# Attention stage of a language-model block: value products for four heads at a time, scores in two row halves, and all steps placed by pair of heads

**Profile.** How to read it: one execution, slowest core, us unless ns; L and a number is a source line. 1 busy time by engine, 2 the same in 40 slices (tenths; PEclk the granted TensorE clock), 3 DMA queues, 4 the chain that set the end, 5 groups by cost and what they waited for, 6 DMA issues and landing times. The chain is left out here.

```text
span 1217.3 us, 31984 instructions
## 1 busy us (share of the span) xinstructions
PE 1048.1 (86%) x9912; PEld 744.2 (61%) x9913; DVE 776.0 (64%) x2701; ACT 541.8 (45%) x967; POOL 646.0 (53%) x928
## 2 busy tenths in 40 slices
PE   0796974999999999999999971599999999999995
PEld 0242430555555555655555650489999899998995
DVE  6676766667888888888888743345554455544452
ACT  2464550455555555555555551333343334433341
POOL 6424241345555665555555662256666666666653
PEclk9978685899999999999999995799999999999998
DMA  6678784344444444445544310233322232222322
GB/s 222 203 239 287 254 287 103 90 94 110 106 105 107 107 114 110 96 113 109 111 104 103 84 45 22 68 38 53 48 46 49 48 52 44 46 48 51 51 45 27
DMA packets 151373, 122.95 MB, mean 101 GB/s; under 512 B 52490, under 2 KB 144906, under 8 KB 151117
## 3 DMA queue, kind: packets, MB, share of 16 engines
q1 hardware_dynamic: 132060, 95.23, 30.0%
q0 software_dynamic: 19200, 26.33, 11.8%
HBM read 84.05 MB, written 37.59 MB: 100 GB/s over the span
## 5 line engine op out<-in xcount | busy, mean ns | idle before, releaser
L902 DVE CUSTOM_DVE_ANT_0 junk<-psum,masks 128x384 bf16<-128x384 f32 x512 | 276.8, 550 | 67.5 <-PE psum L1112 62.0
L863 ACT ACTIVATE probs<-psum 128x768 f32<-128x768 f32 x256 | 207.4, 811 | 210.0 <-PE psum L1126 207.9
L1390 ACT ACTIVATE gel<-psum,b_col 128x256 f32<-128x256 f32 x312 | 131.0, 471 | 254.7 <-PE psum L1527 254.7
L1366 POOL DMA_INDIRECT out<-y,dst_row x78 | 158.0, 2025 | 158.4 <-DVE y L1477 139.6
L798 POOL TENSOR_SCALAR_AFFINE_SELECT probs<-probs 128x256 f32<-128x256 f32 x256 | 107.8, 421 | 230.5 <-ACT probs L863 229.2
L1138 PE MATMUL psum<-probs,vs 128*17 128x128 f32 x3072 | 214.7, 275 | 1.9 <-POOL probs L800 1.4
L1527 PE MATMUL psum<-xT_e,w 128*128 128x256 f16 x1872 | 212.5, 274 | 2.8 <-ACT xT_e L1381 2.8
L1542 PE MATMUL psum<-w,h 128*128 x1872 | 210.6, 273 | 0.0
L1527 PEld LDWEIGHTS psum<-xT_e,w 128*128 x1872 | 183.9, 98 | 25.3 <-issue 3.2
L1112 PE MATMUL psum<-ks,qz 112*128 112x384 f16 x512 | 149.3, 341 | 54.6 <-DMA ks<-valid_row 18.8
L1542 PEld LDWEIGHTS psum<-w,h 128*128 128x128 f16 x1872 | 181.6, 98 | 20.4
(11 more groups left out here) (152 smaller groups left out, 1210.1 us busy)
## 6 DMA issues: line engine op xcount, KB each, us to landing
w_in<-w SPq DMA_DIRECT2D x32, 512.0 KB, 5.4
vs<-v_rows SPq DMA_DIRECT2D x32, 408.0 KB, 4.7
ks<-k_stack SPq DMA_DIRECT2D x64, 192.0 KB
ks<-k_stack SPq DMA_DIRECT2D x64, 96.0 KB
v_rows<-v_t SPq DMA_DIRECT2D x8, 544.0 KB, 4.1
pe_xs<-pe_tab SPq DMA_DIRECT2D x32, 128.0 KB, 4.4
h_rows<-h_t SPq DMA_DIRECT2D x32, 128.0 KB, 4.0
q_stack<-qk SPq DMA_DIRECT2D x32, 128.0 KB, 2.2
```

The lines of the kernel that those rows point to most:

```text
L863: a_.activation(probs[:, p % 4, :, :, :].rearrange("p j a t -> p (j a t)"), flat_pt(p), ACT.Exp, scale=SCALE).then_inc(s_exp, 1)
L902: v_.tensor_tensor_reduce(out=junk[:, s % 2, :], in0=psum[:, s % 2, 0:3 * P], in1=masks[:, r, :], scale=1.0, scalar=-3.0e38, op0=ALU.add, ...
L1366: nc.gpsimd.indirect_dma_start(k.out, bass.IndirectOffsetOnAxis(dst_row[:, u, h:h + 1], 0), y[:, u, h, :], None, compute_op=ALU.add).then_ ...
L1390: nc.scalar.activation(gel[:, u % 2, f, :], psum[:, bank, at:at + SLOT], ACT.Gelu_apprx_tanh, bias=k.b1_col[:, bass.ds(e * FC + f, 1)], sc ...
```

**Timings so far.**

| | before |
|---|---|
| time, median of 3 runs | 1217.77 us (1216.8 to 1219.76) |
| the profiled execution's own time | 1219.09 us |
| its span in the profile | 1217.3 us |
| TensorE busy | 1048.1 us, 86% |
| VectorE busy | 776.0 us, 64% |
| ScalarE busy | 541.8 us, 45% |
| GpSimd busy | 646.0 us, 53% |
| granted TensorE clock, mean | 0.935 |

**Task.**

```python
qkv = (layernorm(h) @ Wqkv + bqkv)                 # D 256, H 16, Dh 16, W 128
scores = einsum('bhnqd,bhnkd->bhnqk', qb, kwin) / sqrt(256)   # 128 queries x 384 keys
scores = where(abs(kpos - qpos) <= W and 0 <= kpos < S, scores, -1e30)
out = einsum('bhnqk,bhnkd->bhnqd', softmax(scores), vwin)
h = h + out @ Wout + bout
gate = softmax(layernorm(h) @ Wg + bg)             # top 2 of 8
h = h + sum_e gate_e * (gelu(x @ W1[e] + b1[e]) @ W2[e] + b2[e])
```

**Patch.**

- `values` runs once for four heads (two pairs): 12 products of 17 columns by 128, in four groups of 32 output partitions, in place of 6 products in two such groups. Its semaphore counts quads.
- The query stack is no longer zero-padded. Head 0 of a pair has rows 0 to 47 of keys and queries, head 1 has rows 64 to 111, and the row of maxima is row 48 of each half. A score takes 48 rows in place of 112. The transposed scores of a pair are six products of 49 rows by 128 columns, each head into its own bank, in place of three of 113 rows by 256 columns.
- The zeroing of both stacks at the start of the stage is gone; per tile there is one more DMA for the valid row and one more for the row of maxima.
- The transpose of the maxima goes to bank 7, columns 128 to 255, in place of bank 0.
- Where steps stand among the eight pairs is new on all engines; the projection of a tile comes one tile earlier. The last tiles run through the same loop, with four empty turns.

```diff
+QUADS = H // 4
-ONES_ROW = 112
+HALF = P // 2
+MAX_ROW = 48
@@ attend
-        qz = sb("qz", [P, RING, PAIRS, 2, P], F16)
+        qs = sb("qs", [P, RING, PAIRS, P], F16)
-        probs = sb("probs", [P, 4, 3, 2, P], F32)
+        probs = sb("probs", [P, 4, 2, 3, P], F32)
...
-            for t in range(TILES):
-                step(t // RING, t % RING, t)
+            for t in range(TILES + DRAIN):
+                step(t)
@@ sync
-                sp.dma_start(ks[ONES_ROW:ONES_ROW + 1, u, :, :],
-                             k.valid_row[:, :, bass.ds(at, 3 * P)]).then_inc(s_stack[u], 16)
+                for a in range(2):
+                    sp.dma_start(ks[a * HALF + MAX_ROW:a * HALF + MAX_ROW + 1, u, :, :],
+                                 k.valid_row[:, :, bass.ds(at, 3 * P)]).then_inc(s_stack[u], 16)
@@ gpsimd
-            for u in range(RING):
-                g_.memset(ks[:, u, :, :].rearrange("p q t -> p (q t)").bitcast(F32), 0.0).then_inc(s_zero, 1)
...
+                    if known(t):
+                        select(t, p)
+                    if p == 0 and known(t, -3):
+                        x_lo(*tile(t, -3)[1:])
+                    if p == 3 and known(t, -2):
                         inv_std(t - 2)
+                    if p in (5, 6) and known(t, -4):
+                        scatter(*tile(t, -4), (p - 5,))
@@ scalar
+            def exponent(t, p):
+                wait(act, s_pt, t * PAIRS + p + 1)
+                wait(act, s_pv, t * QUADS + p // 2 - 1)
+                a_.activation(probs[:, p % 4, :, :, :].rearrange("p a j t -> p a (j t)"),
+                              scores_t_banks(p), ACT.Exp, scale=SCALE).then_inc(s_exp, 1)
@@ vector
-            for u in range(RING):
-                v_.memset(qz[:, u, :, :, :].rearrange("p q a t -> p (q a t)").bitcast(F32), 0.0).then_inc(s_zq, 1)
...
+                for p in range(PAIRS):
                     if known(t, 2):
+                        maxima(*tile(t, 2), 2 * p)
+                        maxima(*tile(t, 2), 2 * p + 1)
...
+                    if known(t, -1):
+                        if p == 3:
+                            normalise(t - 1)
+                        if p == 5:
+                            att_lo(t - 1)
@@ tensor
-                nc.tensor.matmul(psum[:, s % 2, 0:3 * P], qz[0:ONES_ROW, u, p, a, :], ks[0:ONES_ROW, u, p, :],
+                rows = slice(a * HALF, a * HALF + MAX_ROW)
+                nc.tensor.matmul(psum[:, s % 2, 0:3 * P], qs[rows, u, p, :], ks[rows, u, p, :],
                                  start=True, stop=True).then_inc(s_sc, 1)
@@ scores_t
                 for j in range(3):
-                    at = (2 + 2 * (p % 2)) * 512 + j * 2 * P
-                    last = nc.tensor.matmul(psum[:, at // 512, at % 512:at % 512 + 2 * P], ks[0:ONES_ROW + 1, u, p, j * P:(j + 1) * P],
-                                            qz[0:ONES_ROW + 1, u, p, :, :], start=True, stop=True)
+                    for a in range(2):
+                        rows = slice(a * HALF, a * HALF + MAX_ROW + 1)
+                        last = nc.tensor.matmul(psum[:, 2 + 2 * (p % 2) + a, j * P:(j + 1) * P], ks[rows, u, p, j * P:(j + 1) * P],
+                                                qs[rows, u, p, :], start=True, stop=True)
@@ values
-                wait(pe, s_sel, (t * PAIRS + p + 1) * 2)
+                wait(pe, s_sel, (t * PAIRS + 2 * q + 2) * 2)
                 for j in range(3):
-                    for a in range(2):
-                        s = 2 * p + a
-                        last = nc.tensor.matmul(psum[32 * (s % 4):32 * (s % 4) + VW, 6, (s // 4) * P:(s // 4 + 1) * P],
-                                                vs[:, u % 2, j, a * PAIRS + p, :], probs[:, p % 4, j, a, :],
+                    for n in range(4):
+                        p, a = 2 * q + n // 2, n % 2
+                        last = nc.tensor.matmul(psum[32 * n:32 * n + VW, 6, q * P:(q + 1) * P],
+                                                vs[:, u % 2, j, a * PAIRS + p, :], probs[:, p % 4, a, j, :],
                                                 start=(j == 0), stop=(j == 2), skip_group_check=True)
@@ the order of TensorE in a tile
+                for p in range(PAIRS):
+                    if known(t):
+                        scores_t(*tile(t), p)
+                    if known(t, 2):
+                        scores(*tile(t, 2), 2 * p)
+                        scores(*tile(t, 2), 2 * p + 1)
+                    if p == 1:
+                        if known(t, -1):
+                            values(*tile(t, -1), QUADS - 1)
+                        if known(t, -4):
+                            rank(t - 4)
                         if known(t, 1):
+                            max_transpose((t + 1) % RING, t + 1)
+                    if p in (3, 5, 7) and known(t):
+                        values(*tile(t), p // 2 - 1)
+                    if p == 3 and known(t, -1):
+                        out_transpose(t - 1)
+                    if p == 4 and known(t, -3):
+                        x_transpose(*tile(t, -3)[1:])
+                    if p == 5 and known(t, -3):
                         gate(t - 3)
+                    if p == 6 and known(t, -1):
+                        att_transpose(t - 1)
                     if p == 7 and known(t, -1):
+                        project(t - 1)
```

More of the change, by code:

```diff
@@ L601 @@
 ROUTE_STEPS = 16
+DRAIN = 4
 def attend(k):
@@ L669, in over_tiles, with known, tile, scores_t_banks @@
         def over_tiles(step):
-            for t in range(TILES):
-                step(t // RING, t % RING, t)
[L674 to L680, removed]
+            for t in range(TILES + DRAIN):
+                step(t)
+        def known(t, n=0):
+            return 0 <= t + n < TILES
+        def tile(t, n=0):
+            return (t + n) // RING, (t + n) % RING, t + n
+        def scores_t_banks(p):
+            return psum[:, 2 + 2 * (p % 2):4 + 2 * (p % 2), 0:3 * P]
         @block.sync
@@ L736, in store_x, with body @@
                 sp.dma_start(k.x_rows[bass.ds(t * P, P), :], x2[:, u, :]).then_inc(s_xo[u], 16)
-            def body(i, u, t):
+            def body(t):
                 if known(t, 1):
-                    max_row(*ahead(i, u, 1))
+                    max_row(*tile(t, 1)[:2])
                 if known(t, 3):
-                    load(*ahead(i, u, 3))
-                    load_mask(*ahead(i, u, 3))
+                    load(*tile(t, 3)[:2])
+                    load_mask(*tile(t, 3)[:2])
                 if known(t, 1):
-                    load_values(*ahead(i, u, 1))
+                    load_values(*tile(t, 1)[:2])
+                if known(t, -3):
+                    store_x(*tile(t, -3)[:2])
                 if known(t, -2):
[L747 to L750, removed]
+                    store(*tile(t, -2)[:2])
+                if known(t):
+                    load_residual(*tile(t)[:2])
             for t in range(3):
-                sp.wait_ge(s_zero, t + 1)
-                sp.wait_ge(s_zq, t + 1)
                 load(0, t)
@@ L791, in scatter, with select, body @@
                       .then_inc(s_sc1[u], 16)
-            def body(i, u, t):
-                for p in range(PAIRS):
[L796 to L802, removed]
+            def select(t, p):
+                held(pool, k.s_passed, (s_exp, t * PAIRS + p + 1))
+                pr = probs[:, p % 4, :, :, :]
+                g_.affine_select(out=pr[:, :, 0, :], in_=pr[:, :, 0, :], compare_op=ALU.is_ge, fill=0.0, base=0,
+                                 pattern=[[0, 2], [-1, P]], channel_multiplier=1).then_inc(s_sel, 1)
+                g_.affine_select(out=pr[:, :, 2, :], in_=pr[:, :, 2, :], compare_op=ALU.is_ge, fill=0.0, base=0,
+                                 pattern=[[0, 2], [1, P]], channel_multiplier=-1).then_inc(s_sel, 1)
+            def body(t):
+                for p in range(PAIRS):
+                    if known(t):
[3 more added lines that the diff above has]
+                    if p == 3 and known(t, -2):
                         inv_std(t - 2)
[L804 to L807, removed]
+                    if p in (5, 6) and known(t, -4):
+                        scatter(*tile(t, -4), (p - 5,))
             over_tiles(body)
[L810 to L817, removed]
             for u in range(RING):
@@ L853, in gate_exp, with body @@
                               accum_out=gs[:, 1:2]).then_inc(s_ge, 1)
-            def body(i, u, t):
-                for p in range(PAIRS):
-                    if p == 0 and known(t, -2):
-                        att_copy(t - 2)
-                    if p == 6 and known(t, -1):
-                        att_hi(t - 1)
[L861 to L867, removed]
+            def exponent(t, p):
[3 more added lines that the diff above has]
+                              scores_t_banks(p), ACT.Exp, scale=SCALE).then_inc(s_exp, 1)
+            def body(t):
+                for p in range(PAIRS):
+                    if p == 7 and known(t, -1):
```

(138 more changed lines are left out.)

50 lines of the change are left out of this document (23 added, 27 removed).

**Effect.** The kernel now needs 6.1% more time.

| | before | after |
|---|---|---|
| time, median of 4 runs | 1218.76 us | 1293.99 us (1288.3 to 1297.51) |
| ratio | | 1.0614 (95% interval 1.0569 to 1.0658) |
| span in the profile | 1217.3 us | 1286.5 us |
| granted TensorE clock, mean | 0.935 | 0.782 |

What follows compares the result with a forecast made beforehand. VectorE was to bound the attention stage: tiles of 14.0 in place of 16.15 us save 67 us over 31 tiles, dropped zeroing about 1, less 18 for the clock, giving 1168 us from 1218.76, between 1138 and 1197.

Steps and rivals of the forecast that it cites:

- The products get shorter: Attention stage, TensorE per pair: values fall from 0.77 to about 0.39 us, transposed scores from 0.42 to about 0.21, scores stay 0.33.
- 18 us set against the gain for the clock: Whole kernel: 18 us of loss allowed for a lower granted TensorE clock, after 0.72 was seen between 130 and 200 us.
- 11.4 us of TensorE work: Attention stage, per tile: TensorE needs 7.4 us for eight pairs, 11.4 us with the rest, so it no longer sets the pace.
- busy shares that it called near: TensorE in the new attention stage comes near the busy share of about 47 us of 70, which was granted only 0.72.
- way to the other side: Attention stage: clock at half for most of it, about 20 us a tile, time near 1340 us; slower by over 0.3% given 0.08.
- VectorE sets a tile of 14.0 us: Attention stage: VectorE, its work unchanged at 13.2 us a tile, sets the pace; with 0.8 us of waits a tile takes 14.0.

**Why the prediction was wrong.**

**Main cause of the measured outcome.** In the attention stage the clock granted to TensorE fell from a mean of 0.98 to one of 0.63 over the stage's tiles, changing between its two levels of 2.4 and 1.2 GHz, and a tile went from 15.86 to 18.26 us. Over 31 tiles these 2.40 us are 74 us, about the whole loss of 75. The fall came with two parts of the change together, in the new order of steps: values of four heads side by side, and scores over 48 rows of the array in place of 112. With the scores' full height put back (and with it two DMAs a tile fewer), all else as after the change, the clock was 0.99 over these tiles and the kernel took 1181.4 us, 37.5 us less than before the change and 112.6 us less than the change. The loads of keys, queries, rows of ones and masks are not the reason: with these left out of the changed kernel after the first tiles the clock stayed at 0.60. With either part alone in the old order the clock stayed at 0.98 and the kernel was faster too: 1195.5 us with the four-head values, 1198.2 us with the half-height scores.

**The products get shorter: right, and one more did.** The prediction took 0.39 us a pair for the values and 0.21 for the transposed scores; the trace after has 0.39 and 0.18 at full clock. It left the two scores of a pair at 0.33 us, since the second waits for VectorE. Where it did not have to wait, the two overlapped as well, and from them to the values it was 0.26 us in place of 0.42. So TensorE had even less to do than the sum said.

**The step that failed: 18 us set against the gain for the clock.** The sum took it from a stretch of the first stage (TensorE busy about 47 of 70 us, clock 0.72), as a small loss on a tile of 14.0 us. No step of the sum leads from that clock to 18 us, and its own numbers ask for more: 11.4 us of TensorE work at a clock of 0.72 are 15.8 us a tile, 1.8 us over the 14.0, and 57 us over 31 tiles. The busy shares that it called near were 67% in that stretch and 81% for 11.4 of 14.0 us. The clock fell further, to a mean of 0.63 over the tiles. The measured price is at least the distance to the kernel with full-height scores, 112.6 us: the sum without its 18 us is 1150 us, that kernel took 31 us more, and the fall of the clock came on top. At half clock the values of two pairs took 1.41 us where they took 0.78, and a tile at a mean clock of 0.59 took 18.95 us, near the 20 us that the prediction had given its way to the other side, in which the clock falls to half for most of the stage. That mechanism was the right one: a mean of 0.63 between the two levels is about three quarters of the tiles' time at the lower one. Its price of 1340 us was 46 us too high, and a slower kernel had been given a chance of only 0.08.

**The busy share was the wrong measure.** The prediction compared busy shares. But TensorE was busy 85% of the tiles' time at a clock of 0.63, and in the kernels with four-head values in the old order and with full-height scores 80 and 82% at 0.98 and 0.99. The busy row counts a product of 48 rows like one of 112 (a score of 384 columns has a mean of 332 ns at 48 rows and 330 ns at 112, both at full clock), and grows when the clock falls (489 ns for the same score at a clock of 0.55). Six added products of 128 rows a pair, of no use, took the clock to 0.93 and the time to 1240.3 us; the same number over 64 rows took the clock to 0.81 only, and the time lay between 1276.1 and 1305.4 us, no clear gain. The Trainium skill, "TensorE: Matmul & The Clock Gate", Part 1, says that the clock is set "based on how busy the PE has been recently"; the runs agree, if busy is not what the profile's busy row shows. The section "HAM oscillation — how this bites in real kernels" of the same page of the Trainium skill ties the fall to idle gaps. Here the longest wait of TensorE was 1.1 us, and making that one shorter, with the gate's exponent one pair earlier (17.7 to 7.5 us in 400), left the clock at 0.60 and the time at 1280.0 us. In the kernel with four-head values in the old order TensorE idled 20% of the tiles' time, against 15% in the changed one, and kept 0.98.

**VectorE sets a tile of 14.0 us: the term was too small.** At full clock VectorE does set the pace: with full-height scores it was busy 90.7 us of 100. But the mean tile was 14.93 us and a steady one about 15.1. Of that 0.907 x 15.1 = 13.7 us are VectorE's busy time (13.2 forecast) and 1.4 its waits (0.8 forecast). VectorE's time was called unchanged; over the tiles it is 13.1 to 13.3 us a tile in every kernel with the new order and 12.6 in every one with the old. The kernel with full-height scores, at 1181.4 us, lies inside the forecast range, but it is not the kernel that the sum was for: without the 18 us for the clock the sum was 31 us too low for it.

**The new loads: not in the sum.** In the new order masks and keys came late: with the added products VectorE waited 6.7 us in 100 for masks. Whether two more DMAs a tile did that, or the maxima negated a pair later, is not shown. With the added products, leaving most loads out was worth 29 us (1240.3 to 1211.5 us), part of it through the clock, which went from 0.93 to 0.98. At the clock of the changed kernel it was worth 5 us (1289.3 us), within the spread of the runs.

**What stays open.** How much of the clock each part takes is not separated, and what it is in the products that keeps the clock up is not shown. The kernel with full-height scores also keeps TensorE at them 0.31 us a pair longer (0.75 us from the first transposed score to the values, against 0.44). The added products of 64 rows overlap with others and took 0.33 us a pair, those of 128 rows 0.42, so these two do not separate the rows from the time. That 0.31 us with 112 rows gave a clock of 0.99, and 0.33 us with 64 rows 0.81, speaks for the rows; but half-height scores kept the clock in the old order, so the rows alone are not it. Putting the values and the transposed scores one after the other in the new order was meant to give back time alone; it gave back part of the values' time only (0.51 us a pair), the clock was 0.84 and the time 1250.3 us. In the old order the values took 0.77 us a pair beside the half-height scores, and no run had both parts in the old order, so what the new order adds is open too.

**What to carry to other kernels.**

Packing small products side by side makes each step shorter but can cost TensorE its clock; when another engine takes over the pace, look at the granted clock first, and try each part of the packing alone, since here each part gained in the old order and both together, in the new one, lost. A busy share is no forecast of the clock: here it was higher at a clock of 0.63 (85%) than at 0.99 (82%). If a kernel is slower with less work on TensorE, try to give back height before adding products of no use: here zero rows cost TensorE 0.31 us a pair and gave 1181.4 us, and the added products cost 0.42 us a pair and gave 1240.3.

**What the runs showed of the hardware that was not expected.**

- Products of no use made a kernel faster: 3.4 us a tile of them took it from 1294.0 to 1240.3 us.
- Two kernels that kept TensorE about equally longer at each pair than the change did (0.33 and 0.31 us) had clocks of 0.81, with added products of 64 rows, and 0.99, with scores over 112 rows in place of 48. That the rows are the reason is not shown.
- Products of two row halves overlap even when all of one half are issued first: six of them took 0.18 us between starts, as when they alternate. The two scores of a pair, one in each half, started 4 ns apart.
